# Output projection of two sequences at a time by seven block products instead of eight

**Profile.** One profiled execution on the slowest core, in us unless ns is written; L12 is line 12 of the kernel. 1 busy time (PEld: TensorE's weight loads), 2 busy tenths in 40 slices (PEclk: granted clock), 3 DMA queues, 4 the chain that ended last, 5 costly groups with the idle time before them and its releaser, 6 DMA issues.

```text
span 1166.9 us, 19570 instructions
## 1 busy us (share of the span) xinstructions
PE 1127.1 (97%) x6256; PEld 956.6 (82%) x6256; DVE 680.7 (58%) x1330; ACT 644.2 (55%) x2034; POOL 396.9 (34%) x300
## 2 busy tenths in 40 slices
PE   5679999999999999999999999998999999999998
PEld 2578888888888888888888888887988888888887
DVE  1468777877787778777877787779422222122121
ACT  1368788878887888788878887876311001001000
POOL 1344454545454545454545454535000000000000
PEclk9989999999999999999999999999999999999999
DMA  9935222241224222322231223122244443443442
GB/s 286 268 100 149 100 61 76 58 96 64 74 58 97 60 76 58 90 68 76 58 89 68 76 58 92 47 91 73 95 158 162 162 153 117 162 146 124 162 144 90
DMA packets 54680, 123.84 MB, mean 106 GB/s; under 512 B 9216, under 2 KB 29824, under 8 KB 54528
## 3 DMA queue, kind: packets, MB, share of 16 engines
q1 hardware_dynamic: 53936, 123.39, 34.7%
q10 hardware_dynamic: 720, 0.14, 0.1%
HBM read 89.92 MB, written 33.59 MB: 106 GB/s over the span
## 4 chain that ended last, share of the span: by engine, by line
PE 77%; ACT 10%; DVE 5%; DMA 4%; issue 3%; ACTq 0%; SPq 0%; POOL 0%; DVEq 0%
PE bank L593 21%; PE bank L546 12%; PE bank L545 12%; PE bank L544 12%; PE bank L552 7%; PE bank L565 7%; ACT probs L896 5%; ACT h L843 2%; ACT y_corr L818 2%; PE bank L649 2%; PE bank L650 2%; DMA probs<-w_ada_t 1%; DVE pt_lo L1031 1%; DVE yt L1169 1%; DMA yt<-w_ada_t 1%
## 5 line engine op out<-in xcount | busy, mean ns | idle before, releaser
L544 PE MATMUL bank<-w_hi,h_hi 128*128 128x512 f32 (+1 forms) x576 | 215.1, 373 | 5.4 <-DVE w_lo L1031 5.4
L546 PE MATMUL bank<-w_hi,h_lo 128*128 128x512 f32 (+1 forms) x576 | 217.0, 377 | 0.0
L545 PE MATMUL bank<-w_lo,h_hi 128*128 128x512 f32 (+1 forms) x576 | 216.0, 375 | 0.0
L489 POOL TENSOR_TENSOR probs<-probs,rsum 128x512 f32<-128x512 f32 x128 | 135.3, 1058 | 200.5 <-DVE rsum L1159 200.5
L593 PE MATMUL bank<-w_hi,h_hi 128*128 128x512 f32 x496 | 200.1, 403 | 0.0
L593 PE MATMUL bank<-w_hi,h_lo 128*128 128x512 f32 x496 | 195.4, 394 | 0.0
L593 PE MATMUL bank<-w_lo,h_hi 128*128 128x512 f32 x496 | 194.3, 392 | 0.0
L896 ACT ACTIVATE probs<-bank,negmax 128x128 f32<-128x128 f32 x512 | 181.0, 372 | 8.1 <-DVE negmax L1153 5.8
L818 ACT ACTIVATE h_hi<-h 128x512 fp32r<-128x512 f32 (+1 forms) x80 | 57.4, 718 | 136.4 <-PE bank L546 88.8
L544 PEld LDWEIGHTS bank<-w_hi,h_hi 128*128 128x128 f32 x576 | 109.4, 190 | 26.7 <-DVE w_lo L1031 6.0
L479 POOL TENSOR_TENSOR xt<-xt,stat 128x1024 f32<-128x1024 f32 x32 | 78.6, 2456 | 147.7 <-DMA xt<-x_t 112.0
(11 more groups left out here) (96 smaller groups left out, 2196.3 us busy)
## 6 DMA issues: line engine op xcount, KB each, us to landing
xin<-x_in SPq DMA_DIRECT2D x48, 512.0 KB, 3.3
xt<-x_t SPq DMA_DIRECT2D x32, 512.0 KB, 6.2
y_dram<-yt SPq DMA_DIRECT2D x32, 512.0 KB, 6.8
out<-probs SPq DMA_DIRECT2D x32, 512.0 KB, 3.0
h<-y_dram SPq DMA_DIRECT2D x16, 512.0 KB, 4.7
xt<-y_dram SPq DMA_DIRECT2D x16, 512.0 KB, 5.1
xt<-x_in SPq DMA_DIRECT2D x16, 512.0 KB, 4.4
stat<-stat_dram SPq DMA_DIRECT2D x32, 128.0 KB, 5.3
```

The costliest lines, as they stand in the source:

```text
L489: pool.tensor_tensor(probs[:, u], probs[:, u], rsum[:, u, :].unsqueeze(2).to_broadcast([P, G, P]), ALU.mult).then_inc(p_ready, 1)
L544: pe.matmul(acc, a_hi, b_hi, start=(n == 0), stop=False)
L545: pe.matmul(acc, a_hi, b_lo, start=False, stop=False)
L546: last = pe.matmul(acc, a_lo, b_hi, start=False, stop=(n == len(pairs) - 1))
```

**Old kernel.**

- median of 3 runs: 1170.82 us
- profiled execution, span: 1166.9 us
- TensorE (PE) busy: 1127.1 us, 97%
- VectorE (DVE) busy: 680.7 us, 58%
- ScalarE (ACT) busy: 644.2 us, 55%
- GpSimd (POOL) busy: 396.9 us, 34%
- chain that ended last, share on PE: 77%

**Task.**

```python
# x (32, 128, 1024), cond (32, 1024), all float32; 16 heads of 64, 4 KV heads, latent 256
scale, shift = split(cond @ W_ada.T + b_ada)
h = (x - mean) * rsqrt(var + 1e-5) * (1 + scale) + shift
q = rope(h @ Wq.T)                                  # 1024 -> 1024
c_kv = h @ Wkd.T                                    # 1024 -> 256
k, v = rope(c_kv @ Wku.T), c_kv @ Wvu.T             # 256 -> 256 each
attn = softmax(q @ k.T / 8)                         # nothing is masked at T = 128
y = attn @ v
out = x + y @ Wo.T                                  # 1024 -> 1024, what the change acts on
```

**Patch.** The output projection of two sequences is taken as a product of 2 x 2 blocks: the rows are the two sequences, the contraction is halved (4 tiles of 128) and so are the columns of Wo (512 each). The seven products of Strassen's scheme (Winograd's form) replace the eight block products, each in the same three passes, so a pair takes 7 x 12 = 84 matmuls of 512 columns in place of 96. GpSimd forms the four sums of y blocks for each pair and, once, the four combinations of Wo blocks. ScalarE and VectorE split seven left operands of 512 columns for each pair (before: two of 1024), through four slots, and split seven quarters of Wo of 2048 columns (before: four pieces of that size). Three banks of a pair carry running sums or single products; VectorE adds banks into the residual tile in eight additions for each pair (before: four). Wo is laid out in quarters, one of which is loaded twice, and the seven split quarters lie in the place of Wq, the latent weights and the staging slots. Loads and stores move pairs.

```diff
+class Pair:
+    def __init__(self, quad, i):
+        self.quad, self.i = quad, i
+    @property
+    def index(self):
+        return self.quad * 4 + self.i
+    @property
+    def par(self):
+        return self.i % 2
+    @property
+    def exists(self):
+        return not isinstance(self.quad, int) or 0 <= self.index < B // 2
+    def next(self):
+        return Pair(self.quad, self.i + 1) if self.i < 3 else Pair(self.quad + 1, 0)
+    def after(self, per, k):
+        return self.quad * (4 * per) + (self.i * per + k)
+    def turns(self, k):
+        return self.quad * (2 * k) + (self.i // 2 * k + k)
+PRODUCTS = 7
+SUMS = 8
+Y11_W11, S1_T1, S2_T2, S4_W22, S3_T3, Y12_W21, Y22_T4 = range(PRODUCTS)
+SLOTS = 4
...
+        HALF = KD // 2
+        piece_at = place["stage"]
+        raw = [stage[:, n].rearrange("p k n -> p (k n)") for n in range(NS)]
+        raw.append(over("raw_last", [P, HALF * BANK], place["wkv_hi"])[:])
+        home = {
+            Y11_W11: (place["wkd_hi"], place["wkd_lo"]),
+            S1_T1: (place["w_hi0"], place["w_hi0"] + 8192),
+            S2_T2: (place["w_lo0"], place["w_lo0"] + 8192),
+            S4_W22: (place["w_hi1"], place["w_hi1"] + 8192),
+            S3_T3: (place["w_lo1"], place["w_lo1"] + 8192),
+            Y12_W21: (piece_at + 8192, piece_at + 2 * 8192),
+            Y22_T4: (piece_at, place["wkv_hi"]),
+        }
+        wo_hi = [over(f"wo_hi{n}", [P, HALF, BANK], home[n][0], F32R) for n in range(PRODUCTS)]
+        wo_lo = [over(f"wo_lo{n}", [P, HALF, BANK], home[n][1], F32R) for n in range(PRODUCTS)]
+        y_in = [over("y_in0", [P, 2, 2, BANK], place["xt"]), over("y_in1", [P, 2, 2, BANK], place["xin"])]
+        x_res = [over("x_res0", [P, 2, 2, BANK], place["rot"]), over("x_res1", [P, 2, 2, BANK], place["probs"])]
+        s3 = over("s3", [P, BANK], place["ckv"])
+        s24 = over("s24", [P, BANK], place["ckvt_lo"])
+        def left(q, n):
+            return {Y11_W11: y_in[q][:, 0, 0, :], S1_T1: y_in[q][:, 1, 0, :], S2_T2: s24[:], S4_W22: s24[:],
+                    S3_T3: s3[:], Y12_W21: y_in[q][:, 0, 1, :], Y22_T4: y_in[q][:, 1, 1, :]}[n]
...
+            def load_y(p):
+                wait(sp, left_split, p.after(PRODUCTS, -PRODUCTS))
+                sp.dma_start(y_in[p.par][:].rearrange("p a c n -> p a (c n)"),
+                             y_dram[bass.ds(p.index * 2 * P, 2 * P), :].rearrange("(a p) n -> p a n", a=2)
+                             ).then_inc(y_loaded[p.par], 16)
+            @of_existing
+            def load_residual(p):
+                if not (isinstance(p.quad, int) and p.index < 2):
+                    sp.wait_ge(out_stored[p.par], p.turns(32) - 32)
+                sp.dma_start(x_res[p.par][:].rearrange("p a c n -> p a (c n)"),
+                             x[bass.ds(p.index * 2 * P, 2 * P), :].rearrange("(a p) n -> p a n", a=2)
+                             ).then_inc(res_loaded[p.par], 16)
+            def store_result(p, a):
+                sp.wait_ge(summed, p.after(SUMS, 7 + a))
+                sp.dma_start(out[bass.ds(p.index * 2 * P + a * P, P), :],
+                             x_res[p.par][:, a].rearrange("p c n -> p (c n)")).then_inc(out_stored[p.par], 16)
+            def pair_step(p):
+                ahead = p.next().next()
+                if ahead.exists:
+                    sp.wait_ge(left_split, p.after(PRODUCTS, PRODUCTS))
+                load_y(ahead)
+                store_result(p, 0)
+                store_result(p, 1)
+                load_residual(ahead)
...
+            sp.wait_ge(kv_done, B)
+            sp.dma_start(raw[3], wo_t[2]).then_inc(raw_loaded[3], 16)
+            sp.wait_ge(wo_split, 2)
+            sp.wait_ge(t_ready, 2)
+            sp.dma_start(raw[1], wo_t[1]).then_inc(raw_loaded[4], 16)
+            sp.wait_ge(qt_done, QC * B)
...
-            def wo_low(w):
-                pool.wait_ge(w_hi_ready, w)
-                hi, lo, src = parts(w)
-                pool.tensor_tensor(lo, src, hi, ALU.subtract).then_inc(wo_split, 1)
-            step(LAST.prev())
-            step(LAST)
-            wo_low(W_O[0])
-            normalize_probs(LAST.prev(), 3)
-            wo_low(W_O[2])
-            for u in range(UNITS):
-                normalize_probs(LAST, u)
+            def turned(dst, a, b):
+                pool.tensor_tensor(dst, a, b, ALU.subtract).then_inc(t_ready, 1)
+            def combine(dst, a, b, op):
+                pool.tensor_tensor(dst, a, b, op).then_inc(s_ready, 1)
+            @of_existing
+            def early_sums(p):
+                y = y_in[p.par]
+                pool.wait_ge(y_loaded[p.par], p.turns(16))
+                wait(pool, left_split, p.after(PRODUCTS, S3_T3 + 1 - PRODUCTS))
+                combine(s3[:], y[:, 0, 0, :], y[:, 1, 0, :], ALU.subtract)
+                pool.wait_ge(s_ready, p.after(4, 1))
+                combine(y[:, 1, 0, :], y[:, 1, 0, :], y[:, 1, 1, :], ALU.add)
+            @of_existing
+            def middle_sum(p):
+                y = y_in[p.par]
+                pool.wait_ge(s_ready, p.after(4, 2))
+                wait(pool, left_split, p.after(PRODUCTS, S4_W22 + 1 - PRODUCTS))
+                combine(s24[:], y[:, 1, 0, :], y[:, 0, 0, :], ALU.subtract)
+            @of_existing
+            def late_sum(p):
+                y = y_in[p.par]
+                pool.wait_ge(left_split, p.after(PRODUCTS, S2_T2 + 1))
+                combine(s24[:], y[:, 0, 1, :], s24[:], ALU.subtract)
+            last = LAST
+            step(last.prev())
+            normalize_probs(last.prev().prev(), 3)
+            pool.wait_ge(raw_loaded[0], 16)
+            pool.wait_ge(raw_loaded[1], 16)
+            turned(raw[1], raw[1], raw[0])
+            for u in range(3):
+                normalize_probs(last.prev(), u)
+            pool.wait_ge(kv_done, B)
+            early_sums(Pair(0, 0))
+            normalize_probs(last.prev(), 3)
+            pool.wait_ge(wo_split, 1)
+            pool.wait_ge(raw_loaded[2], 16)
+            turned(raw[0], raw[2], raw[1])
+            pool.wait_ge(kt_done, B)
+            middle_sum(Pair(0, 0))
+            pool.wait_ge(raw_loaded[4], 16)
+            turned(raw[1], raw[2], raw[1])
+            late_sum(Pair(0, 0))
+            normalize_probs(last, 0)
+            normalize_probs(last, 1)
+            pool.wait_ge(wo_split, 6)
+            turned(raw[3], raw[3], raw[0])
+            normalize_probs(last, 2)
+            early_sums(Pair(0, 1))
+            normalize_probs(last, 3)
+            middle_sum(Pair(0, 1))
+            late_sum(Pair(0, 1))
+            def sums_of(p):
+                early_sums(p)
+                middle_sum(p)
+                late_sum(p)
+            for i in range(2, 4):
+                sums_of(Pair(0, i))
+            with pool.Fori(1, B // 8) as quad:
+                for i in range(4):
+                    sums_of(Pair(quad, i))
...
+            def product(p, n):
+                slot = p.after(PRODUCTS, n) % SLOTS if isinstance(p.quad, int) else (p.i * PRODUCTS + n) % SLOTS
+                pe.wait_ge(left_split, p.after(PRODUCTS, n + 1))
+                if n == Y11_W11:
+                    wait(pe, summed, p.after(SUMS, 6 - 2 * SUMS))
+                elif n in (S2_T2, S4_W22, S3_T3):
+                    pe.wait_ge(summed, p.after(SUMS, n - 1))
+                acc = bank[4 * p.par + {Y11_W11: 0, S2_T2: 0, S3_T3: 0, Y12_W21: 1, S1_T1: 2, S4_W22: 2, Y22_T4: 3}[n]]
+                adds = n in (S2_T2, S3_T3, S4_W22)
+                hi, lo = (t[:, slot // 2, slot % 2 * HALF:(slot % 2 + 1) * HALF, :] for t in (h_hi, h_lo))
+                last = None
+                for k in range(HALF):
+                    for m, (a, w) in enumerate(((hi, wo_hi[n]), (hi, wo_lo[n]), (lo, wo_hi[n]))):
+                        last = pe.matmul(acc[:], a[:, k, :], w[:, k, :], start=(not adds and k == 0 and m == 0),
+                                         stop=(k == HALF - 1 and m == 2), skip_group_check=adds)
+                last.then_inc(product_done, 1)
             last = LAST
+            first, second = Pair(0, 0), Pair(0, 1)
             pe.wait_ge(q_mul, last.count(QC, 1))
-            output_piece(FIRST, 0)
+            pe.wait_ge(wo_split, 1)
+            product(first, Y11_W11)
             prob_transposes(last.prev(), 2)
-            output_piece(FIRST, 1)
+            pe.wait_ge(v_split, B)
+            pe.wait_ge(k_mul, B)
+            pe.wait_ge(wo_split, 2)
+            product(first, S1_T1)
             scores(last, 0)
             q_transposes(last, 1)
             weighted_values(last.prev(), 1)
             scores(last, 1)
             prob_transposes(last.prev(), 3)
             weighted_values(last.prev(), 2)
-            pe.wait_ge(q_mul, last.count(QC, 2))
-            output_piece(FIRST, 2)
+            pe.wait_ge(wo_split, 3)
+            product(first, S2_T2)
             scores(last, 2)
             weighted_values(last.prev(), 3)
-            output_piece(FIRST, 3)
```

(213 more changed lines are left out.)

139 lines of the change are left out of this document (58 added, 81 removed).

**After the run.** Run time went up by 0.82%.

The changed kernel takes 1179.1 us (median of 4 runs, 1177.53 to 1182.89) against 1170.45 us before: a ratio of 1.0082 with a 95% interval of 1.0061 to 1.0103, so it is slower, by 0.8%. The profiled executions span 1175.6 us after and 1166.9 us before.

The account below looks back on a forecast made before the run. The prediction took TensorE to bound the kernel in the output stage: 1170.8 us less 43.7 us of removed matmuls plus 13 us given back at the transition makes 1140 us, range 1128 to 1153 us.

Parts of the forecast that it names:

- The removed matmuls, 43.7 us: Output stage: 192 matmuls of 512 columns fewer over 16 pairs, at 0.228 us each, 43.7 us less.
- The added work hides in the steady stage: Steady stage: per pair, VectorE's 9.7, GpSimd's 5.7 and ScalarE's under 5 us should hide behind TensorE's 19.1 us.
- The rival, VectorE pacing a pair at 24 us: Steady stage: GpSimd and VectorE contend on SBUF, VectorE paces pairs at about 24 us, some 1217 us; slower overall: 0.04.
- The transition gives back 13 us: Transition into the output stage: splitting seven quarters of Wo instead of four stalls TensorE, giving back 13 us.
- one stall near 5 us: Transition, before the seventh product: the fourth combination begins only once the sixth quarter is split; TensorE stalls near 5 us.
- one near 6 us: Transition: a TensorE stall near 6 us expected at the fourth product.
- 2 us for all else: Transition: 2 us of loss expected beside the two stalls near 5 and 6 us.
- the links of single chains (4.61, 1.92 and 2.42 us): Transition: combination 4.61 us, copy 1.92 us, remainder 2.42 us; 8.95 us from a combination's start to its product.

**Why the prediction was wrong.**

The forecast was 1140 us, faster; the kernel took 1179.1 us against 1170.45 us, slower.

**The removed matmuls, 43.7 us: right.** 192 matmuls of 512 columns at 0.228 us each leave the output stage. The pace is unchanged: 438 and 439 matmuls in 100 us after the change, 439 before.

**The added work hides in the steady stage: right.** The forecast was 9.7 us of VectorE, 5.7 us of GpSimd and under 5 us of ScalarE in a pair of 19.1 us. Measured in the steady 100 us: 54 to 55, 28 to 29 and 23 us, that is 10.3 to 10.6, 5.4 to 5.5 and 4.4 to 4.5 us for a pair, with TensorE never idle. The rival, VectorE pacing a pair at 24 us, did not occur, so the slower outcome came another way than the one named for it.

**The transition gives back 13 us: wrong, 52.4 us.** This is the step that failed: the cost of the stretch in which Wo is split and the first products are woven into the last attention, put at one stall near 5 us, one near 6 us and 2 us for all else. In the profiles TensorE's idle time rose by 41.0 us (39.8 to 80.8 us), and 11.4 us of the removed matmul time came back as busy time, at least 6.7 us of it in four products that ran at a lower clock; 52.4 - 43.7 is the measured 8.7 us. The forecast had added up the links of single chains (4.61, 1.92 and 2.42 us) and taken each chain to begin when its inputs were there. The 5 us before the seventh product measured 2.24 us and the 6 us before the fourth 3.18 us. The large waits stood where it had put 2 us for all else: 11.61 us before the fifth product, 5.50 us before the sixth and 5.67 us before the third product of the second pair. Another 10.45 us (1.20, 2.83, 3.35 and 3.07 us) were lost on the way to the third product.

**The main cause is the order of the instructions on VectorE and ScalarE at the transition.** Small splits of left operands with ready inputs stood behind splits of Wo, exponentials and additions that themselves waited for TensorE, which then stood waiting for the small split. With the same instructions and only their order changed on these two engines, from the fifth product on, the kernel took 1151.37 us: 27.7 us less, more than half of the 52.4 us, ratio 0.984 (0.9818 to 0.9862) to the kernel before, which turns the loss into a gain. TensorE's waits from the fifth product on fell from 29.65 to 4.40 us. The Trainium skill, page "Perfetto Trace Analysis", section "Tensor Engine Instruction", says that VectorE, ScalarE and GpSimd are strictly first in, first out; by that rule, the trace agrees: a left operand whose sum was ready at 791.84 us, and whose last wait (for the fourth sum) was met at 822.42 us, was copied at 838.14 us, right behind a 1.92 us copy of Wo, and its low part began at 841.10 us, behind a 2.29 us split of Wo and an addition.

**GpSimd's combinations are second, and part of their price may be masked.** With its four combinations of Wo cut from 2048 to 16 columns each (the rest left out), in the original order, the kernel took 1172.87 us, 6.2 us less and still not faster than before. With the later half of the transition reordered the same cut is worth 9.5 us (1151.37 to 1141.9), and with all of it reordered 12.2 us (1149.24 to 1137.06); these prices are uncertain by an estimated 3 to 4 us either way, so the growth is indicated and not shown. Whether it is the combinations' own time or their hold on VectorE was not separated. With both, 42.0 of the 52.4 us are recovered, but only 29.9 us (1179.1 to 1149.24) with all of the work done.

**The late residual is no cause by itself.** The chain of waits in the profile put 7.05 us on its load, but with the addition that waits for it moved back the kernel took 1179.3 us. TensorE's wait only moved, from 3.35 us ahead of an attention matmul to the third product (3.07 to 6.13 us): the split of Wo that VectorE could now begin 2.7 us earlier ran beside a combination and took 4.12 instead of 2.26 us.

**Open:** the fastest kernel, all reordered and with narrow combinations, is at 1137.06 us, 10.3 us above 1170.45 - 43.7 = 1126.75 us. In its profile TensorE is idle for 49.5 us (39.8 us before the change); the longest wait left is 4.17 us, before the third product, which then took 5.44 us at a lower clock. Three more splits of Wo and the quarter loaded again are left in it; they were not separated, and no run priced the splits alone (a kernel meant to, with combinations, copies and remainders of Wo all narrow, gave no time).

**What to carry to other kernels.**

A gain of matmuls in the steady stage has to be set against the stage that prepares it. There, walk the queues: for each wait of TensorE, note what stands ahead of the needed instruction on its own engine and what that waits for, round the loop back to TensorE. Here the split of a ready operand, written behind the split of the next quarter of Wo and the last exponentials, left TensorE waiting 11.61 us; written ahead of them, it left no wait before that product. A step of the chain of waits that shows 7 us may gain nothing when removed if the next instruction behind it is as late, and a cost that looks small under a bad order (6.2 us) is worth measuring again once the order is right (12.2 us here, though the uncertainties of the two numbers touch).

**What the runs showed of the hardware.**

VectorE instructions of 128x512 with both inputs in SBUF that started beside one of GpSimd's combinations ended just after it. In the changed kernel, VectorE's and GpSimd's timelines:

```profile
802.36 0.68 DVE L1306 TENSOR_TENSOR q_rope<-bank,cosq 128x512 f32<-128x512 f32 x1
802.96 0.68 DVE L1307 TENSOR_TENSOR rot<-bank,sinq 128x512 f32<-128x512 f32 x1
803.67 3.77 DVE L1335 TENSOR_TENSOR q_rope<-q_rope,rot 128x512 f32<-128x512 f32 x1
...
801.86 5.04 POOL L614 TENSOR_TENSOR stage<-stage 128x2048 f32<-128x2048 f32 x1
```

The two with an input in a PSUM bank kept their 0.68 us beside the combination; the third, of the same size, took 3.77 us and ended 0.54 us after it. With the combination narrow it took 0.69 us. A remainder of 128x2048 that started beside a combination, in the kernel with the first addition moved back, took 4.12 us and ended 2.15 us after it, near the 2.26 us that it takes alone. The hold also goes the other way: in the changed kernel a multiplication of GpSimd that takes 1.04 us elsewhere took 3.00 us when it started at 798.89 us, beside a remainder of VectorE that ran 2.26 us from 798.73 us. The Trainium skill, page "GPSIMD Engine Reference", section "Specifications", has GpSimd's SBUF interfaces shared with VectorE, with contention for instructions with two SBUF inputs; the trace agrees. So work moved to GpSimd is not free for VectorE while VectorE is on the path: the wait is inside the instruction's duration, and the views of waits do not show it.

The clock fell with the waits. Between 806 and 888 us the granted clock was 0.79 on average. TensorE had waited 1.20, 2.83, 3.35 and 3.07 us with little work between when the third product began at 821.16 us; from 820 to 826 us it was granted 0.55, close to the 1.2 GHz level. In the chain of waits (start, duration, what) that product stands so, and below it the fifth, the sixth, the seventh and the second of the second pair:

```profile
821.16 4.99 PE bank L908 x12
...
845.81 4.64 PE bank L908 x12
...
856.39 4.49 PE bank L908 x12
...
864.02 3.00 PE bank L908 x12
...
876.49 4.58 PE bank L908 x12
```

At 2.4 GHz, 12 matmuls issue in 12 x 0.228 = 2.7 us, and with the end of the last one such a product shows 3.00 us. The four slow ones are 6.7 us longer together, out of the 11.4 us of busy time that came back in the changed kernel. The reordering of the later half alone took only 1.6 us off TensorE's busy time, and with narrow combinations as well 10.2 us (PE busy 1094.8, 1093.2 and 1084.6 us).
